# A decoder layer on one core: side work gets fixed places in a step, weights come in other loads

## The diff under test

The loads of heads 0 to 3 become groups of one head with three transfers each; head 1 is loaded by ScalarE's queue, the others by SyncE's; the later groups are smaller and stand in another order. In step 0 the products are taken in the order high-high, low-high, high-low, each with its own wait. The last third of each head's low part is split on VectorE, and the splits stand before the first sums of a step. The side work has other steps, its second slot stands at the end of TensorE's step, the feed-forward weights are quantised in twelve pieces instead of six, moments are split into statistics and aggregate in different steps, the largest hidden value is found piecewise and its scale set on GpSimd, and the hidden values are rounded on VectorE instead of ScalarE.

```diff
-    PIECES = 3
+    POOL_PIECES = 2
-    W_GROUPS = ((0, 1), (1, 2), (2, 4), (4, 8), (8, 12), (12, 16))
+    W_GROUPS = ((0, 1), (1, 2), (2, 3), (3, 4), (4, 6), (6, 8), (8, 12), (12, 16))
...
-        first = b * H + (2 if b == 0 else 1)
-        slots[first, 0] = ("ctx_turn", b)
-        slots[first + 1, 0] = ("ctx_project", b)
-        slots[first + 2, 0] = ("energies", b)
-        slots[first + 3, 1] = ("attn_turn", b)
+        first = b * H
+        slots[first + (2 if b == 0 else 0), 1] = ("ctx_turn", b)
+        slots[first + (3 if b == 0 else 1), 1] = ("ctx_project", b)
+        slots[first + 8, 0] = ("energies", b)
+        slots[first + 15, 1] = ("attn_turn", b)
         if b < LAST:
...
-            slots[n + 5, 1] = ("x1_turn", b)
-            slots[n + 6, 1] = ("cross", b)
-            slots[n + 9, 0] = ("xq_turn", b)
+            slots[n + 6, 0] = ("x1_turn", b)
+            slots[n + 7, 0] = ("cross", b)
+            slots[n + 11, 0] = ("xq_turn", b)
             for i in range(4):
-                slots[n + 9 + i, 1] = ("gate", b, i)
-                slots[n + 10 + i, 0] = ("up", b, i)
-            slots[n + 14, 0] = ("hq_turn", b, 0)
-            slots[n + 15, 1] = ("hq_turn", b, 1)
-            slots[n + 16, 0] = ("down", b)
+                slots[n + 11 + i, 1] = ("gate", b, i)
+                slots[n + 12 + i, 0] = ("up", b, i)
+            slots[n + H + 1, 0] = ("hq_turn", b, 0)
+            slots[n + H + 2, 0] = ("hq_turn", b, 1)
+            slots[n + H + 3, 0] = ("down", b)
...
             load_x(0)
             load_w(0)
-            load_w(1)
+            load_w(2)
...
-            load_w(2)
+            load_w(3)
...
             load_ctx(0)
+            load_w(4)
             load_wp(0)
-            load_w(3)
+            load_w(5)
             load_ff(0)
+            load_ff(1)
+            load_w(6)
+            load_ff(2)
...
# GpSimd, in each step
-                if n + 2 < H:
-                    split_lo(n + 2, 0)
...
+                        if n + 3 < H:
+                            split_lo(n + 3, t)
+                        if t == 0 and b >= 0:
+                            if s == 0 and b >= 1:
+                                scale_hidden(b - 1)
+                            if s == 4 and b >= 1:
+                                rstd(2, b - 1, slice(0, TT))
...
# TensorE
+                if n == 0:
+                    pe.wait_ge(s_w0hi, 1)
+                    pe.wait_ge(s_xhi, 1)
+                    parts = [(xa, wa, k) for xa, wa in ((xT_hi, w_hi), (xT_lo, w_hi), (xT_hi, w_lo))
+                             for k in range(KC)]
...
-                slot(n, 1)
                 if 0 <= n - 4:
                     project(n - 4)
                 if 0 <= n - 3 < STEPS:
                     turn_y(n - 3)
+                slot(n, 1)
...
# ScalarE, ahead of the steps
-            act.wait_ge(s_wraw[0], 16 * 3 * KC)
-            act.copy(w_hi[:, 0], w_raw[:, 0]).then_inc(s_w0hi, 1)
+            for a in range(3):
+                act.dma_start(w_raw[:, 1].rearrange("p (k a d) -> p k a d", k=KC, a=3)[:, :, a, :],
+                              w_d[a][:, :, D:2 * D]).then_inc(s_wraw[1], 16)
...
# VectorE
-            split_hi(1)
+            x_lo(0, ps[:, YT_BANK, :], s_x0)
+            dve.wait_ge(s_wraw[0], 48)
+            dve.tensor_copy(w_hi[:, 0], w_raw[:, 0]).then_inc(s_w0hi, 1)
...
             split_hi(2)
+            split_lo(2)
...
+                if 0 < n < H - 3:
+                    split_hi(n + 3)
+                    split_lo(n + 3)
...
                 if n < STEPS:
                     sums(n, 0)
...
-                if n + 3 < H:
-                    split_hi(n + 3)
...
+                if 0 <= fb - 1 < LAST and s < 2:
+                    quantise_hidden_at_once(fb - 1, s)
...
             for t in range(TT):
                 take_projection(LAST, slice(t, t + 1))
+                first_moments(LAST, slice(t, t + 1))
+            normed(2, LAST - 1, BOTH, fin, fin).then_inc(s_fin, 1)
             for t in range(TT):
                 norm_x1(LAST, slice(t, t + 1))
```

More of the change, by code:

```diff
@@ L49, in decoder_kernel @@
     for b in range(B):
-        first = b * H + (2 if b == 0 else 1)
-        slots[first, 0] = ("ctx_turn", b)
-        slots[first + 1, 0] = ("ctx_project", b)
-        slots[first + 2, 0] = ("energies", b)
-        slots[first + 3, 1] = ("attn_turn", b)
-        if b < LAST:
-            slots[b * H + (13 if b == 0 else 7), 1] = ("x_turn", b + 1)
-            n = b * H + H
-            slots[n + 5, 1] = ("x1_turn", b)
-            slots[n + 6, 1] = ("cross", b)
-            slots[n + 9, 0] = ("xq_turn", b)
-            for i in range(4):
-                slots[n + 9 + i, 1] = ("gate", b, i)
-                slots[n + 10 + i, 0] = ("up", b, i)
-            slots[n + 14, 0] = ("hq_turn", b, 0)
-            slots[n + 15, 1] = ("hq_turn", b, 1)
-            slots[n + 16, 0] = ("down", b)
[L67 to L70, removed]
+        first = b * H
[3 more added lines that the diff above has]
+        slots[first + 15, 1] = ("attn_turn", b)
+        if b < LAST:
+            slots[first + 9, 1] = ("x_turn", b + 1)
+            n = first + H
+            slots[n + 6, 0] = ("x1_turn", b)
+            slots[n + 7, 0] = ("cross", b)
+            slots[n + 11, 0] = ("xq_turn", b)
+            for i in range(4):
+                slots[n + 11 + i, 1] = ("gate", b, i)
[3 more added lines that the diff above has]
+            slots[n + H + 3, 0] = ("down", b)
+    slots[9, 0] = ("ff_sums",)
+    FF_STEPS = {10: (0, 0), 12: (0, 1), 13: (0, 2), 14: (0, 3), 15: (2, 0), 16: (2, 1), 17: (2, 2), 18: (2, 3),
+                19: (1, 0), 21: (1, 1), 22: (1, 2), 24: (1, 3)}
+    FF_DONE = {part: i + 1 for i, part in enumerate(FF_STEPS.values())}
+    for n, part in FF_STEPS.items():
+        slot = (n + 1, 0) if (n + 1, 0) not in slots else (n + 1, 1)
+        assert slot not in slots
+        slots[slot] = ("ff_turn",) + part
     JOB = {job: i for i, (_, job) in enumerate(sorted(slots.items()))}
@@ L225, in load_w @@
                 first, end = W_GROUPS[g]
-                for k in range(KC):
+                if end - first == 1:
                     for a in range(3):
[L228 to L231, removed]
+                        sp.dma_start(w_raw[:, first].rearrange("p (k a d) -> p k a d", k=KC, a=3)[:, :, a, :],
+                                     w_d[a][:, :, first * D:end * D]).then_inc(s_wraw[g], 16)
+                else:
+                    for k in range(KC):
+                        for a in range(3):
+                            cols = slice(k * W3 + a * D, k * W3 + (a + 1) * D)
+                            sp.dma_start(w_raw[:, first:end, cols],
+                                         w_d[a][:, k, first * D:end * D].rearrange("p (h d) -> p h d", d=D)
+                                         ).then_inc(s_wraw[g], 16)
             def load_x(b):
@@ L306, in split_lo @@
                                    ALU.subtract).then_inc(s_wlo, 1)
-            for i in range(PIECES):
-                split_lo(1, i)
+            pool.wait_ge(s_w0hi, 1)
+            pool.tensor_tensor(w_lo[:, 0, W3:2 * W3], w_raw[:, 0, W3:2 * W3], w_hi[:, 0, W3:2 * W3].bitcast(F32),
+                               ALU.subtract).then_inc(s_w0, 1)
+            for i in range(POOL_PIECES):
+                split_lo(2, i)
             pool.memset(ones[:], 1.0).then_inc(s_const, 1)
             pool.memset(round_col[:], ROUND).then_inc(s_const, 1)
+            pool.memset(minus_one[:], -1.0)
             pool.tensor_copy(ident16[:], ident[:]).then_inc(s_const, 1)
@@ L338, in _ @@
                         pool.tensor_tensor(qk_rstd[:, t, :], qk_sum[:, t, :], minus_half[:], ALU.pow).then_inc(s_rs[t], 1)
[L339 to L346, removed]
+                        if n + 3 < H:
[5 more added lines that the diff above has]
+                                rstd(2, b - 1, slice(0, TT))
+                            if s == 5:
+                                rstd(0, b, slice(0, TT))
+                            if s == 8:
+                                rstd(1, b, slice(0, TT))
+                elif n == STEPS:
+                    scale_hidden(LAST - 1)
+            rstd(2, LAST - 1, slice(0, TT))
             for i in range(3):
@@ L392, in slot @@
                 elif kind == "ff_turn":
-                    i, half = divmod(job[1], 2)
-                    pe.wait_ge(s_wq, job[1] + 1)
-                    for c in range(4):
+                    i, quarter = job[1:]
+                    pe.wait_ge(s_wq, FF_DONE[i, quarter])
+                    for c in range(2):
                         for k in range(2):
-                            of = c * C + k * P if i < 2 else k * BANK + c * P
-                            to = k * BANK + c * P if i < 2 else c * C + k * P
+                            of = c * C + k * P if i < 2 else k * C + c * P
+                            to = k * C + c * P if i < 2 else c * C + k * P
```

(170 more changed lines are left out.)

110 lines of the change are left out of this document (59 added, 51 removed).

## The computation

```python
q, k, v = x @ Wq, x @ Wk, x @ Wv            # per head 256 x 128
q, k = rmsnorm(q), rmsnorm(k)
attn = softmax(q @ k.T / sqrt(128) - dist * slope, causal)
y = rmsnorm(attn @ v)                        # per head
x = layernorm(x + concat(y) @ Wproj)
att2 = softmax((ctx @ xWq.T + xbq) @ (ctx @ xWk.T + xbk).T)
x = layernorm(x + x @ att2.T)
h = sigmoid(quant(x) @ quant(w_gate).T) * (quant(x) @ quant(w_up).T)
x = layernorm(x + quant(h) @ quant(w_down).T)
```

## The kernel as it stood

| | before |
|---|---|
| time, median of 3 | 458.8 us |
| profiled execution, its time | 458.41 us |
| span of the profile | 456.6 us |
| TensorE busy | 405.7 us (89%) |
| VectorE busy | 288.4 us (63%) |
| ScalarE busy | 285.4 us (63%) |
| GpSimd busy | 180.1 us (39%) |

### One profiled run, no edit

The page is one execution under the profiler, slowest core; times in us unless marked ns, Lnnn a source line. Parts: engine busy times, 40 slices in busy tenths (PEclk is TensorE's granted clock), DMA queues, the critical chain, the costliest instruction groups (busy, mean ns, idle before and its releaser), DMA issues.

```text
span 456.6 us, 8725 instructions
## 1 busy us (share of the span) xinstructions
PE 405.7 (89%) x2610; PEld 368.5 (81%) x2620; DVE 288.4 (63%) x902; ACT 285.4 (63%) x797; POOL 180.1 (39%) x283
## 2 busy tenths in 40 slices
PE   3488989999999989999999989999999989996454
PEld 3478878898898989899999989899989989885222
DVE  1356777776647675676556666775566665764663
ACT  2167756676777566776776666776766567772032
POOL 3566666663324433233434433234333433331201
PEclk9799999999999999999999999999999999999765
DMA  4999300000000000000100000000000000000000
GB/s 109 245 352 293 97 0 3 0 1 0 14 1 24 2 2 0 1 1 1 36 1 25 1 1 2 0 1 2 24 1 2 0 2 0 3 2 23 0 1 23
DMA packets 21662, 14.84 MB, mean 33 GB/s; under 512 B 1648, under 2 KB 21360, under 8 KB 21616
## 3 DMA queue, kind: packets, MB, share of 16 engines
q1 hardware_dynamic: 21616, 14.29, 10.8%
HBM read 13.24 MB, written 1.05 MB: 31 GB/s over the span
## 4 chain that ended last, share of the span: by engine, by line
PE 35%; issue 29%; POOL 23%; DVE 5%; SPq 4%; ACT 1%; DMA 1%; POOLq 0%; DVEq 0%; ACTq 0%
POOL qk_rstd L338 12%; PE ps L453 11%; PE ps L495 5%; POOL y_rstd L331 5%; POOL w_lo L305 5%; SPq L229 3%; PE ps L463 3%; PE ps L476 2%; PE ps L470 2%; PE ps L482 1%; PE ps L484 1%; PE ps L483 1%; DMA w_raw<-in_L_attn_Wv 1%; PE ps L503 1%; PE ps L432 1%
## 5 line engine op out<-in xcount | busy, mean ns | idle before, releaser
L338 POOL TENSOR_TENSOR qk_rstd<-qk_sum,minus_half 128x2 f32<-128x2 f32 x128 | 92.0, 719 | 164.1 <-DVE qk_sum L745 163.6
L453 PE MATMUL ps<-w_hi,xT_hi 128*128 128x384 f32 x256 | 100.4, 392 | 9.6 <-DVE qk_n L739 6.1
L745 DVE TENSOR_REDUCE qk_sum<-sq 128x2 f32<-128x258 f32 x128 | 53.6, 419 | 74.2 <-ACT sq L642 73.4
L453 PE MATMUL ps<-w_hi,xT_lo 128*128 128x384 f32 x256 | 87.7, 343 | 0.0
L453 PE MATMUL ps<-w_lo,xT_hi 128*128 128x384 f32 x256 | 87.4, 342 | 0.0
L739 DVE TENSOR_TENSOR qk_n<-ps,qk_rstd 128x256 f32<-128x256 f32 x128 | 54.3, 424 | 46.1 <-POOL qk_rstd L338 45.4
L642 ACT ACTIVATE sq<-ps 128x256 f32<-128x256 f32 x128 | 49.2, 384 | 46.6 <-PE ps L453 45.5
L331 POOL TENSOR_TENSOR y_rstd<-y_sum,minus_half 128x2 f32<-128x2 f32 x64 | 44.1, 689 | 61.9 <-DVE y_sum L906 61.9
L495 PE MATMUL ps<-wp,yT 128*128 128x256 f32 x256 | 66.7, 383 | 1.1 <-ACT yT L667 1.1
L453 PEld LDWEIGHTS ps<-w_hi,xT_hi 128*128 128x128 f32 x256 | 49.3, 193 | 12.0 <-issue 6.4
L690 ACT ACTIVATE sqy<-ps 128x258 f32<-128x258 f32 x64 | 24.9, 389 | 48.5 <-PE ps L484 48.5
(11 more groups left out here) (149 smaller groups left out, 784.6 us busy)
## 6 DMA issues: line engine op xcount, KB each, us to landing
wp<-in_L_attn_Wproj SPq DMA_DIRECT2D x4, 512.0 KB, 5.9
w_raw<-in_L_attn_Wq SPq DMA_DIRECT2D x6, 256.0 KB, 5.9
w_raw<-in_L_attn_Wk SPq DMA_DIRECT2D x6, 256.0 KB, 6.2
w_raw<-in_L_attn_Wv SPq DMA_DIRECT2D x6, 256.0 KB, 5.5
x_sb<-in_x SPq DMA_DIRECT2D x4, 256.0 KB, 2.7
ff_raw<-in_L_ffn_w_gate SPq DMA_DIRECT2D x1, 1024.0 KB, 8.0
ff_raw<-in_L_ffn_w_up SPq DMA_DIRECT2D x1, 1024.0 KB, 10.1
ff_raw<-in_L_ffn_w_down SPq DMA_DIRECT2D x1, 1024.0 KB, 11.6
```

Of the source, the lines that this page charges most:

```text
L338: pool.tensor_tensor(qk_rstd[:, t, :], qk_sum[:, t, :], minus_half[:], ALU.pow).then_inc(s_rs[t], 1)
L453: last = pe.matmul(ps[:, t, 0:W3], xa[:, b % 2, k, tok], wa[:, h, k * W3:(k + 1) * W3], start=(i == 0), stop=(i == len(parts) - 1))
L745: dve.tensor_reduce(qk_sum[:, t, :], sq[:, t], AX.X, ALU.add).then_inc(s_ss[t], 1)
```

## Timing with the edit

Faster: a run takes 4.4% less time than it did.

The kernel after takes 438.58 us (438.14 to 438.66, three runs) against 458.8 us: ratio 0.9556, 95% interval 0.9494 to 0.9619, 20.2 us faster. The profiled execution took 438.66 us, its span is 436.9 us; TensorE is busy for 402.6 us (92%) of it, VectorE for 296.4 us (68%).

A forecast was written before the change was run, and what follows sets the result against it. Bounds: TensorE waiting on loads and normed q and k at the start, TensorE nearly saturated in the middle, a chain through all engines at the end. 458.8 - 6 - 5 + 1.5 is about 449 us, range 438 to 457.

The forecast's parts named there:

- the term of the middle: Middle batches: side work leaves VectorE's and ScalarE's path to the next norm; 5 us gained, idle time bounding it near 6.
- may add some: Middle: waits that hide inside modelled matmuls may add to the gain bounded near 6 us; no size of their own.
- The start: First steps: single-head loads, head 1 from the other queue; 6 us back of TensorE's 9.63 us of idle time.
- step 1 would wait on VectorE for head 4: Start: the reason for expecting only 6 us back of the 9.63 us of idle time.
- The end: Last chain: hidden rounding, turns and third normalisation come there too; plus 1.5 us, an estimate.
- The way to a slower kernel: Late load of head 4 or 6 stops early steps, end grows 5 us: about 464 us; slower by over 1%: 0.10.

## Looking back

### Why the gain was twice what was forecast

The direction was right, 438.6 us lies at the low edge of the stated 438 to 457, but the gain was 20.2 us and the forecast 9.8.

- **The main cause** of the 20.2 us is the new layout of the steps, not the loads: with the old loads and the old first head alone put back the kernel takes 445.2 us, so the rest of the change is worth 13.7 of the 20.2 us. Before, TensorE stood at the turning of q and k, because side work filled VectorE's step ahead of the norm that this needs. The loads act on the start alone: from the second head to the last, the kernel before takes 382.4 us, the kernel after 365.5 us, and the kernel after with the old loads 365.5 us too.
- **The step that failed** is the term of the middle: 5 us, sized from TensorE's idle time of 1.9 us a batch, times three. The 1.9 us were those of 40 us, not of a batch of some 99 us, and batch 0 was left out without a reason. Measured between the starts of one instruction that each step has once, the turning of q and k, the middle gave 16.8 us: 8.9 in batch 0 and 7.9 in the other three. Between the same starts, TensorE's idle time fell from 6.9 to 0.7 us in batch 0 and from 7.3 to 1.9 us in the other three, which shows 11.7 us. The other 5.1 us are in time that matmul rows call busy (368.1 us before, 363.0 us after, with 2444 and 2433 matmuls), since the profile models where a matmul ends. The weight loads were busy there for 341.6 and 340.8 us, so most of it was waits, not work. That such waits "may add some" was said, and not sized.
- **The sum** gave 9.5 us, 10.2 us short of the 19.7 us between the spans: 11.8 us too little for the middle, 2.0 us too much for the start, 0.4 us too much lost at the end.
- **What the wait was**, in batch 0 of the kernel before (timeline of VectorE, GpSimd and TensorE; the lines give one step):

```profile
58.49 0.42 DVE L739 TENSOR_TENSOR qk_n<-ps,qk_rstd 128x256 f32<-128x256 f32 x1 [0.92 <-POOL qk_rstd L338]
...
59.51 0.75 DVE L873 TENSOR_SCALAR ff_raw<-ff_raw,w_inv 128x1024 f32<-128x1024 f32 x1
60.30 0.69 DVE L874 TENSOR_SCALAR ff_raw<-ff_raw 128x1024 f32<-128x1024 f32 x1
61.02 0.69 DVE L877 TENSOR_SCALAR ff_q<-ff_raw 128x1024 bf16<-128x1024 f32 x1
61.63 0.41 DVE L745 TENSOR_REDUCE qk_sum<-sq 128x2 f32<-128x258 f32 x1
...
62.12 0.98 POOL L338 TENSOR_TENSOR qk_rstd<-qk_sum,minus_half 128x2 f32<-128x2 f32 x1 [2.98 <-DVE qk_sum L745]
...
63.66 0.63 PE L463 MATMUL ps<-ident,qk_n 128*128 128x128 f32 x4 [1.83 <-DVE qk_n L739]
```

  On VectorE, between the norm of the first token tile (58.49) and the sums of the second (61.63), stand 2.8 us of side work, the scale of the feed-forward weights and a piece of 1024 of their columns, so GpSimd idles 2.98 us and TensorE 1.83 us. That step took 7.54 us; after, with no side work between the two, 5.27 us. Of the 8.9 us of batch 0, 2.3 us are at this step, and 3.7 us at the two steps that held the cross-attention's energies and weights beside the absolute sums of the feed-forward weights (7.77 and 6.50 us before, 5.26 and 5.27 us after).
- **Which part of the layout.** Each undone alone in the kernel after: feed-forward weights in pieces of double size, with both halves of the hidden values rounded in one step, cost 7.1 us (1.8 for the weights; the rest came with the hidden values, which the kernel before handled in another way, some 1.4 us of it at a lower granted clock), side work ahead of the sums of the second token tile 2.8, cross-attention in earlier steps 2.2, and GpSimd's whole share of the split 0.5, within the spread. The order, the early cross-attention and the double weight pieces undone together cost 5.8 us. Some 11 of the 16.8 us are thus not tied to one part: the other moved slots, the moments cut in two and the hidden values' new path were not undone alone, and stay open.
- **Parts that must match.** The second of TensorE's two places for side work, put back alone ahead of the output projection, costs 13.2 us, but that is no gain over the kernel before: it is the wait for a bank that VectorE now reads late. The new order (sums of the second tile ahead of the side work) put alone into the kernel before costs 29 us, with that second place moved too 27 us. The order pays in the new steps and costs in the old ones.
- **The start**: 6 us forecast, 4.0 us by the second head. Step 1 starts 4.9 us earlier, but then TensorE waits 1.58 us for the norm of the first head's second tile, a wait that the forecast did not have. The old loads alone put back cost 6.6 us, since VectorE's splits now stand ahead of its sums and wait for them (4.48 us for head 2, 2.58 us for head 4). The reason given for counting 6 of the 9.6 us of idle time, that step 1 would wait on VectorE for head 4, was wrong: VectorE's conversions of heads 2 to 15 start with no idle time for a load.
- **The end**: 1.5 us lost was forecast, 1.1 us measured. The way to a slower kernel, late loads of heads 4 and 6, did not come.

What the sum lacked can be read in TensorE's weight loads: from 30 to 100 us they were busy for 58.63 us before and 65.69 us after, from 200 to 300 us for 90.86 and 93.37 us. The Trainium skill, Perfetto Trace Analysis, Identifying the Most-Contended Engine, says that matmul busy time is no good measure of how near TensorE is to its limit, and names the weight loads' busy share beside the FLOPs; the trace agrees, for in the kernel before the loads left 11.4 and 9.1 us open where the matmul rows left 6.2 and 2.3.

VectorE's busy share was only 63%, and yet it made TensorE wait; cutting its pieces in two is part of what shortened the waits. The same page, Optimizing Scalar/DVE Operations, says that where such an engine is not saturated but leaves gaps on others, breaking up its instructions may help. The trace agrees: with the feed-forward weights quantised in pieces of double size, the last head of batch 1 came 1.8 us later (197.41 against 195.64 us).

### What to carry to other kernels

Give every step of a software pipeline a budget: the period of the busiest engine less what each other engine does in every step. Side work that overfilled a step delayed the next link of the chain in either order tried here, and an average busy share didn't show it. Size a gain from the step-to-step interval of one recurring instruction over all stages, the first included (in batch 0 of the kernel before these ran from 4.95 to 7.76 us, which could be read ahead of the change), and not from idle time in a sample; and move a reader of a shared buffer together with its writer.

### What the runs showed of the hardware

Cutting a VectorE instruction in two isn't free: the three quantising instructions take 0.81, 0.70 and 0.69 us on 1024 columns before and 0.50, 0.46 and 0.43 us on 512 after (means), 0.16 to 0.23 us more for each pair. VectorE's busy time grew by 8.0 us in all, 6.0 us of it for the part of the split that came from GpSimd, and the kernel got faster all the same.

TensorE's granted clock was 0.50 from 15 to 20 us in both kernels, the lower of its two levels, 1.2 GHz. TensorE was busy for 3.74 us of these after and 1.81 us before; ahead of that it had idled 1.97 us up to 13.30 in the kernel after, and in the kernel before it stood idle for the 6.15 us up to 18.18. Near the end a longer wait came with a lower clock: with the double pieces TensorE idled 2.39 us up to 399.15 us, and the granted clock from 399 to 403 us was 0.57; in the kernel after it idled 1.00 us up to 393.55 us, and the clock from 395 to 399 us was 1.00.
